# A gated graph-network stage rewritten as a program of its own, with three groups of rows in flight

## The edit

`node_phase("gate")` is replaced by a new function, `gate_phase()`. The bias is added to the target half alone (its other columns are zero). VectorE's order in step i becomes gate_input(i), evict(i-2), join(i-1), mix(i) and the two scale_shifts; ScalarE's becomes gate(i), evict(i-2), two square roots, mixed_norm(i), normalise(i-1), turned(i-1). `tmp`, `tm2` and the small tiles exist twice. VectorE evicts only the 64 columns of the target half; ScalarE evicts the other 192, of which 128 go into `keep` and 64 into a narrower `slab`, and each table row is stored in two pieces, from `slab` and from `keep`. The transposes start block by block, and the first four blocks' projections start before the other three are copied.

```diff
--- before.py
+++ after.py
@@ new function gate_phase @@
+        def gate_phase():
+            HF = F // 2
+            RING = 4
+            with Phase(nc) as cx:
+                L = "gate_"
+                hb = sb(L + "hb", [P, 2, GB, F], fp32, cx)
+                tmp = sb(L + "tmp", [P, 2, GB, F], fp32, cx)
+                tm2 = sb(L + "tm2", [P, 2, GB, F], fp32, cx)
+                gskip = sb(L + "gskip", [P, 2, GB, F], fp32, cx)
+                hT = sb(L + "hT", [P, GB * P], fp32, cx)
+                slab = sb(L + "slab", [P, 2, GB, HF], fp32, cx)
...
+                pA = ps(cx, L + "pA", [P, GB + 1, P])
+                pH = ps(cx, L + "pH", [P, 8, P])
+                pG = ps(cx, L + "pG", [P, RING, 4 * F])
...
+                with nc.Block() as block:
+                    @block.sync
+                    def _(sp):
+                        for g in range(GROUPS):
+                            sp.wait_ge(s_eva, (g + 1) * GB)
+                            sp.dma_start(rows_of(tab_ax, g, 0, HF), slab[:, g % 2]).then_inc(s_st[g % 2], 16)
+                            sp.dma_start(rows_of(tab_ax, g, HF, HF + F), of_group(keep, g)).then_inc(s_st[g % 2], 16)
+                        sp.wait_ge(s_st[0], 32 * ((GROUPS + 1) // 2))
+                        sp.wait_ge(s_st[1], 32 * (GROUPS // 2))
+                    @block.gpsimd
+                    def _(pool):
+                        def skip_part(g):
+                            if g >= 2:
+                                pool.wait_ge(s_z, g - 1)
+                            nc.gpsimd.tensor_tensor(gskip[:, g % 2], of_group(keep, g),
+                                                    wgs[:].unsqueeze(1).to_broadcast([P, GB, F]), ALU.mult
+                                                    ).then_inc(s_skip, 1)
+                        def affine(g):
+                            t = tm2[:, g % 2]
+                            for u in range(GB):
+                                pool.wait_ge(s_n1, g * GB + u + 1)
+                                nc.gpsimd.tensor_tensor(t[:, u, :], t[:, u, :], row_of["gamma"][:], ALU.mult
+                                                        ).then_inc(s_scaled, 1)
+                                if u >= 1:
+                                    pool.wait_ge(s_scaled, g * GB + u)
+                                    nc.gpsimd.tensor_tensor(t[:, u - 1, :], t[:, u - 1, :], row_of["beta"][:], ALU.add)
+                            pool.wait_ge(s_scaled, (g + 1) * GB)
+                            nc.gpsimd.tensor_tensor(t[:, GB - 1, :], t[:, GB - 1, :], row_of["beta"][:], ALU.add
+                                                    ).then_inc(s_affine, 1)
+                        skip_part(0)
+                        for g in range(GROUPS):
+                            if g + 1 < GROUPS:
+                                skip_part(g + 1)
+                            affine(g)
+                    @block.tensor
+                    def _(pe):
+                        def turn_sums(g):
+                            if g >= 1:
+                                pe.wait_ge(s_read, g)
+                            for u in range(GB):
+                                at = (g * GB + u) * P
+                                nc.tensor.matmul(pA[:, u, :], acc[:, at:at + P], ident[:], start=True, stop=True)
+                                last = nc.tensor.matmul(pA[:, GB, u:u + 1], acc[:, at:at + P], wgc[:, 0:1],
+                                                        start=True, stop=True)
+                            last.then_inc(s_sums, 1)
+                        def project(g):
+                            if g >= 1:
+                                pe.wait_ge(s_hT, 2 * g)
+                            for u in range(GB):
+                                pe.wait_ge(s_h, g * GB + u + 1)
+                                nc.tensor.transpose(pH[:, u, :], hb[:, g % 2, u, :], ident[:]).then_inc(s_ht, 1)
+                            for u in range(GB):
+                                n = g * GB + u
+                                if u == 0:
+                                    pe.wait_ge(s_hT, 2 * g + 1)
+                                if u == FIRST:
+                                    pe.wait_ge(s_hT, 2 * g + 2)
+                                if n >= RING:
+                                    pe.wait_ge(s_eva, n - RING + 1)
+                                nc.tensor.matmul(pG[:, n % RING, 0:2 * F], hT[:, u * P:(u + 1) * P], w_of["gate"][:],
+                                                 start=True, stop=True).then_inc(s_mm, 1)
+                        turn_sums(0)
+                        for i in range(GROUPS + 1):
+                            if i + 1 < GROUPS:
+                                turn_sums(i + 1)
+                            if i >= 1:
+                                project(i - 1)
+                    @block.scalar
+                    def _(ae):
+                        def gate(g):
+                            ae.wait_ge(s_z, g + 1)
+                            nc.scalar.activation(zgate[:, g % 2, :], z[:, g % 2, :], ACT.Sigmoid, bias=col[:, 1:2]
+                                                 ).then_inc(s_gate, 1)
+                        def deviation(g, k, var, std):
+                            ae.wait_ge(var, g + 1)
+                            nc.scalar.activation(rs[:, k, g % 2], rs[:, k, g % 2], ACT.Sqrt).then_inc(std, 1)
+                        def mixed_norm(g):
+                            ae.wait_ge(s_nb1, g + 1)
+                            for u in range(GB):
+                                nc.scalar.activation(tm2[:, g % 2, u, :], tmp[:, g % 2, u, :], ACT.Identity,
+                                                     scale=rs[:, 0, g % 2, u:u + 1], bias=nb[:, 0, g % 2, u:u + 1]
+                                                     ).then_inc(s_n1, 1)
+                        def normalise(g):
+                            ae.wait_ge(s_nb, g + 1)
+                            if g >= 2:
+                                ae.wait_ge(s_ht, (g - 1) * GB)
+                            for u in range(GB):
+                                nc.scalar.activation(hb[:, g % 2, u, :], x_nat[:, g * GB + u, :], ACT.Relu,
+                                                     scale=rs[:, 1, g % 2, u:u + 1], bias=nb[:, 1, g % 2, u:u + 1]
+                                                     ).then_inc(s_h, 1)
+                        def turned(g):
+                            ae.wait_ge(s_ht, g * GB + FIRST)
+                            if g >= 1:
+                                ae.wait_ge(s_mm, g * GB)
+                            nc.scalar.activation(hT[:, 0:FIRST * P].rearrange("p (u n) -> p u n", n=P), pH[:, 0:FIRST, :],
+                                                 ACT.Copy).then_inc(s_hT, 1)
+                            ae.wait_ge(s_ht, (g + 1) * GB)
+                            nc.scalar.activation(hT[:, FIRST * P:GB * P].rearrange("p (u n) -> p u n", n=P),
+                                                 pH[:, FIRST:GB, :], ACT.Copy).then_inc(s_hT, 1)
+                        def evict(g):
+                            if g >= 2:
+                                ae.wait_ge(s_st[g % 2], 32 * (g // 2))
+                            for u in range(GB):
+                                n = g * GB + u
+                                p = pG[:, n % RING, :]
+                                ae.wait_ge(s_evd, n + 1)
+                                nc.scalar.activation(keep[:, n, :], p[:, HF:HF + F], ACT.Copy)
+                                nc.scalar.activation(slab[:, g % 2, u, :], p[:, 0:HF], ACT.Copy).then_inc(s_eva, 1)
+                        for i in range(GROUPS + 2):
+                            if i < GROUPS:
+                                gate(i)
+                            if i >= 2:
+                                evict(i - 2)
+                            if 1 <= i <= GROUPS:
+                                deviation(i - 1, 1, s_var, s_std)
+                            if i < GROUPS:
+                                deviation(i, 0, s_var1, s_std1)
+                                mixed_norm(i)
+                            if 1 <= i <= GROUPS:
+                                normalise(i - 1)
+                                turned(i - 1)
+                    @block.vector
+                    def _(dve):
+                        c = Chain(dve, s_c)
+                        def variance(of, k, g, var):
+                            for u in range(GB):
+                                last = nc.vector.bn_stats(stats[:, k, u, :], of[:, u, :])
+                            c.link(last)
+                            nc.vector.memset(spacer[:], 0.0)
+                            for u in range(GB):
+                                last = nc.vector.bn_aggr(mv[:, k, u, :], stats[:, k, u, :])
+                            c.link(last)
```

(93 more changed lines are left out.)

## What the kernel has to compute

```python
# agg: attention sums of layer 0 by destination; skip = feat @ Ws + bs
g = sigmoid(concatenate([skip, agg, skip - agg]) @ Wg + bg)
rst = g * skip + (1.0 - g) * agg
rst = layernorm(rst) * gamma + beta
rst = where(rst >= 0, rst, alpha * rst)
x = x + rst
h = maximum(layernorm(x), 0.0)
# what layer 1 reads of h, projected once per node
#   h @ mlp_w1[:F]  (64 columns, the source half), h @ conv_w (128 columns),
#   h @ mlp_w1[F:] + mlp_b1 (64 columns, the target half)
```

## Where the time went without the edit

| | us |
|---|---|
| median of 3 runs | 6254.38 (6250.01 to 6258.38) |
| profiled execution, own time | 6252.73 |
| profiled execution, span | 6250.9 |
| gate stage, VectorE's first instruction starts | 1196.29 |
| gate stage, start of VectorE's last instruction | 1389.77 |
| next stage, VectorE's first instruction starts | 1394.94 |
| busy from 1196 to 1396: PE, DVE, ACT, POOL | 92.68, 115.09, 80.91, 55.42 |
| granted TensorE clock from 1196 to 1396 | 0.59 |

### Profiler output for the unedited kernel

One profiled execution on the slowest core, in us unless ns is written; L12 is line 12 of the kernel. 1 busy time (PEld: TensorE's weight loads), 2 busy tenths in 40 slices (PEclk: granted clock), 3 DMA queues, 4 the chain that ended last, 5 costly groups with the idle time before them and its releaser, 6 DMA issues. The chain is left out here.

```text
span 6250.9 us, 102183 instructions
## 1 busy us (share of the span) xinstructions
PE 4300.0 (69%) x29528; PEld 3344.3 (54%) x29528; DVE 3890.4 (62%) x13935; ACT 2827.8 (45%) x5453; POOL 4180.1 (67%) x4250
## 2 busy tenths in 40 slices
PE   5666666547777776666588888768888854555555
PEld 3666666536666666666444444544444444455444
DVE  5787777754444444998555555355555546666675
ACT  3888888543333333887300000100000047888885
POOL 2777777427777777544477777477777737777773
PEclk9888888756666666999799999879999965555556
DMA  4444444115555555664222222122222223333332
GB/s 137 132 133 134 133 134 134 52 38 149 153 154 153 153 152 140 194 187 143 54 58 58 58 58 58 52 54 58 58 58 58 56 57 82 83 82 84 83 83 57
DMA packets 405633, 617.41 MB, mean 99 GB/s; under 512 B 82382, under 2 KB 258338, under 8 KB 405106
## 3 DMA queue, kind: packets, MB, share of 16 engines
q0 software_dynamic: 155392, 347.47, 21.1%
q1 hardware_dynamic: 246450, 262.42, 15.0%
q10 hardware_dynamic: 3264, 0.99, 0.1%
HBM read 530.85 MB, written 79.70 MB: 98 GB/s over the span
## 5 line engine op out<-in xcount | busy, mean ns | idle before, releaser
L1186 POOL DMA_INDIRECT sum_rows<-tab_row,src_idx x1528 | 1479.4, 968 | 616.6 <-issue 463.2
L1229 PE MATMUL sum_pX<-sum_mask,sum_part 128*128 128x512 bf16 x4998 | 1149.2, 382 | 0.0
L635 POOL DMA_INDIRECT l_rows<-tab_qv,src_idx x832 | 792.4, 952 | 360.7 <-issue 249.5
L635 POOL DMA_INDIRECT l_rows<-tab_wh,src_idx x832 | 787.9, 947 | 345.1 <-issue 252.6
L374 POOL DMA_INDIRECT l_rows<-tab_ax,src_idx x832 | 832.8, 1001 | 276.9 <-issue 253.2
L1327 DVE TENSOR_TENSOR acc<-acc,sum_pA 128x128 f32 x1664 | 475.8, 286 | 850.1 <-PE sum_pA L1258 818.9
L1229 PEld LDWEIGHTS sum_pX<-sum_mask,sum_part 128*128 128x128 bf16 x4998 | 494.2, 99 | 522.0 <-issue 15.1
L678 PE MATMUL l_pA<-l_hotA,l_wrow 128*128 128x128 f32 x3328 | 651.3, 358 | 97.8 <-DVE acc L863 49.2
L1258 PE MATMUL sum_pA<-sum_hot,sum_rows 128*128 128x128 f32 x3056 | 461.8, 298 | 372.7 <-DMA sum_rows<-tab_row,src_idx 369.5
L1258 PEld LDWEIGHTS sum_pA<-sum_hot,sum_rows 128*128 128x128 f32 x3056 | 404.3, 204 | 514.7 <-issue 355.9
L678 PEld LDWEIGHTS l_pA<-l_hotA,l_wrow 128*128 128x128 f32 x3328 | 576.2, 261 | 116.7 <-ACT l_hotA L724 102.9
(11 more groups left out here) (297 smaller groups left out, 8725.1 us busy)
## 6 DMA issues: line engine op xcount, KB each, us to landing
l_line<-dst_at SPq DMA_DIRECT2D x312, 256.0 KB, 3.5
spill<-l_rows SPq DMA_DIRECT2D x104, 512.0 KB
sum_rows<-spill SPq DMA_DIRECT2D x104, 512.0 KB
sum_line<-src_lo SPq DMA_DIRECT2D x104, 256.0 KB
sum_rows<-tab_row,src_idx POOLq DMA_INDIRECT x1528
l_rows<-tab_qv,src_idx POOLq DMA_INDIRECT x832
l_rows<-tab_ax,src_idx POOLq DMA_INDIRECT x832
l_rows<-tab_wh,src_idx POOLq DMA_INDIRECT x832
```

Source lines behind the costliest of these rows:

```text
L635: nc.gpsimd.indirect_dma_start(rows[:, g % R, u, :], None, table, bass.IndirectOffsetOnAxis(src_idx[:, t:t + 1], 0)).then_inc(s_rows[g % R ...
L1186: nc.gpsimd.indirect_dma_start(rows[:, g % R, u, :], None, tab_row, bass.IndirectOffsetOnAxis(src_idx[:, t:t + 1], 0)).then_inc(s_rows[g % ...
L1229: last = nc.tensor.matmul(pX[:, k % 2, :], part[:, i, h, :], mask[:, step % MASKS, :], start=h == 0 and i == 0, stop=h == NB - 1 and i == 2)
```

## Measured

Change in run time: -0.52%.

| | before | after |
|---|---|---|
| median, us | 6256.88 (6250.01 to 6259.42, 5 runs) | 6224.71 (6218.27 to 6225.88, 5 runs) |
| profiled execution, own time, us | 6252.73 | 6225.64 |
| profiled execution, span, us | 6250.9 | 6223.8 |
| gate stage: VectorE's first instruction in it to its first in the next stage, us | 1196.29 to 1394.94: 198.65 | 1194.67 to 1362.92: 168.25 |

The ratio is 0.9948 (0.9934 to 0.9963): the change takes 32 us off, between 23 and 41. The stage is 30.4 us shorter in the traces; the rest of the two executions differs by 3.3 us the other way. It is read from one trace each, and the kernels' own times stand beside it.

The account below looks back on a forecast made before the run. The gate stage was taken as bound by a loop through all engines, 26.4 us a group. Savings of 13.5 and 7 less 5 gave 15.5 us; with a small clock share, 17 off 6254.4: 6237 us, between 6226 and 6247.

Parts of the forecast that it names:

- the clock's share: TensorE, projections: fewer gaps may raise its clock, worth up to 2 us a group, of which a small part was taken.
- The gate's wait goes and the projection becomes the loop: VectorE, gate stage: the 5.2 us wait goes, the projection hangs on the mix's end; groups take 23.4 instead of 26.4 us.
- The minimum takes 0.68 instead of 2.45 us: VectorE's join: it runs with GpSimd's wide multiply already over, so its minimum takes 0.68 instead of 2.45 us.
- No eviction between the first two groups saves 7 us: Between the first two mix ends: GpSimd, join, mix and shifts without eviction take 19.3 instead of 26.4 us.
- The eviction ends 12.8 us after the mix, because a block takes about 0.9 us at half clock: TensorE and VectorE: matmuls start near 6.5 us after the mix, about 0.9 us a block; eviction ends near 12.8.
- Mix and scale_shifts take 5.5 us: VectorE, end of each group: 4.3 us for the mix and 1.2 us for both scale_shifts.
- The late projection counts twice at the end and costs 5 us: After the last mix: the late projection counts twice, 29.6 instead of 24.7 us, which costs 5 us.
- The way that the forecast named to a slower kernel: TensorE: turned sums and transposes at half clock delay the projection about 4 us a group; groups 27.4 us, kernel 6257 us.

## Looking back

### Why the prediction was right in direction and too small

**The cause of the result.** The change saves 30.4 us in the gate stage (198.7 to 168.3 us), the measured 32 us of the kernel. Two of its parts make that. The first is the order: VectorE no longer stands 5.2 us in each group for a gate that ScalarE computes behind other work, and its wide minimum no longer runs beside GpSimd's wide multiply (0.68 instead of 2.45 us). With the order alone (and the double tiles that it needs) the stage took 186.1 us, 12.6 less than before. The second is the handoff by blocks, transposes during the normalisation and projections after the first copy: with the order of before and all the rest of the change the stage took 185.0 us, 13.7 less. Together they bring 30.4, 4 us more than the sum. In the old order what the handoff brings forward is the gate, which ScalarE computes behind both copies (1.8 us a group); in the new one it is the projection, which starts behind the first copy (2.4 us a group). The third part, taking 192 of the 256 columns of the eviction from VectorE (ScalarE, which copied 128 of them before as well, now copies all 192) and storing rows in two pieces, is nearly idle: with the eviction and store of before put back, the stage took 168.7 us and the kernel was still 28 us faster than before (ratio 0.9955, 0.9939 to 0.9972).

**Point by point.** The forecast was a saving of 17 us, 15.5 of it by a sum and 1.5 for a faster TensorE clock, with a range that ended at a saving of 28 us; the kernel took 32 us less. The mechanism was right and its largest miss is a size: the clock's share was put at 1.5 us and was about 10.

- *The gate's wait goes and the projection becomes the loop.* Right. In the changed kernel the mix waits for nothing, and VectorE waits 2.9 us for the first block of the projection. Starting the projection 2.4 us later, with the handoff by whole groups, cost 2.4 us a group and 17.8 us in the stage.
- *The minimum takes 0.68 instead of 2.45 us.* Right, in every group but the first, where GpSimd's multiply (at 1213.04, 2.07 us) still runs beside it and it takes 2.40 us.
- *No eviction between the first two groups saves 7 us.* It saved 8.1. The 19.3 us that the forecast gave this gap are not the sum of its terms: 6.4 us for GpSimd, 5.1 for the join, 4.3 and 1.2 make 17.0, or 18.8 with the minimum at 2.45 us. It took 18.3, with the minimum at 2.40.
- *The eviction ends 12.8 us after the mix, because a block takes about 0.9 us at half clock.* This is the step that failed: it came 10.7 to 12.3 us after, 11.4 on average. The first block arrived when it should (7.4 us after), but the six distances behind it were 0.64 us on average and not 0.9 (the starts of the evictions spanned 3.1 to 4.7 us). The clock's rise had been named, worth up to 2 us a group, and then given only 1.5 us in all. The kernel before projected four blocks, stood 5.9 us for ScalarE to empty the ring of banks, and projected three more, nearly all at a granted clock of 0.50. The changed kernel projects all seven in one run, since ScalarE evicts at once, and the clock rises inside it, behind two to six blocks. Worth 1.4 us a group, 7 us in the five middle gaps. What sets the moment of the rise stays open: the unbroken seven of the last group before took 5.98 us, nearly all at the lower level, and two kernels with extra products on TensorE did not move it ahead of the projection. So the lower level for all seven blocks, which the forecast used, is what the only such row of before showed.
- *Mix and scale_shifts take 5.5 us.* They took 4.9, as the two square roots on ScalarE are hidden behind VectorE's own work; 3 us in all over five groups.
- *The late projection counts twice at the end and costs 5 us.* It cost 1.5, of which 0.5 lie between the last eviction and the next stage (with the single store of before put back they are gone). From the end of the last mix to the last eviction the forecast had 29.6 us and the trace 25.6. Most of the 4.0 us are the clock again: the first of the two projections ended 1.4 us sooner than forecast, and the seven evictions of the second took 3.7 us where seven blocks 0.9 us apart take 5.4. The other 0.9 us can't be placed, since the forecast did not split up its 29.6 us.

Against a sum of 15.5 us these come to 1.1 on the first gap, 10.0 on the middle ones, 3.5 at the end and 0.3 at the start: 30.4. Of these 14.9 us about 10 are the clock in the projections, 7 in the middle and 3 at the end. The way that the forecast named to a slower kernel, turned sums and transposes queueing on TensorE until the projection is late by 4 us a group, did not come about: in the group whose mixed norm started at 1268.1 the turned sums ended at 1271.3, and the first transpose followed 0.16 us later. That is little slack, but there was some. (By its own terms, 1.0 us more on four gaps and 2.7 on the last, and the same 7 and 5 at the two ends, this way gives 6259 and not 6257.)

The Trainium skill, "VectorE: DVE Perf Modes", section "Mode 2×_2P — use both read ports for one tensor", says that an fp32 operation with one tensor source in SBUF may read it through both ports and so give two results a cycle. The trace agrees in direction: the minimum takes 0.68 us for the 896 elements a partition for which the operations with two tensors take 1.09. Beside GpSimd's multiply the same minimum took 2.40 to 2.49 us in every trace where it started within 0.2 us of it, and ended 0.5 us behind it; where no multiply ran it took 0.68. That the multiply is the reason is read from this pattern; no run moved the multiply alone.

### What to carry to other kernels

When a loop runs through several engines, follow it from one fixed moment of a group to the same moment of the next, and check for each new order which chain now closes it: taking out a wait of 5.2 us a group here brought only 12.6 us until the projection was handed over earlier as well. Work moved off an engine that waits for another's pace brings nothing, as the eviction showed, however busy that engine is on average. And where a change alters when TensorE works, forecast its products at both levels of the clock and let the range hold both: here a block took 0.85 us at one and 0.43 at the other, the groups came out in between and differed among themselves, and the one unbroken run of the kernel before (5.98 us) would have pointed at the slow end.

### What the runs showed of the hardware

TensorE can be busy all the time and stay at the lower clock. In the changed kernel's turned sums and transposes, by windows (columns: busy time of PE, PEld, DVE, ACT and POOL with instructions, granted clock, DMA share, GB/s):

```profile
1265.20:1271.30 6.10, 6.08 (x28) 5.99 (x28) 3.73 (x21) 3.40 (x10) 2.62 (x7) 0.50 0.00 0
1271.50:1274.10 2.60, 2.60 (x7) 1.19 (x7) 1.05 (x2) 2.59 (x7) 2.60 (x8) 0.50 0.00 0
```

In 8.7 us of it the clock stayed at 0.50; it rose only in the projection behind them. The Trainium skill, "TensorE: Matmul & The Clock Gate", section "What's actually happening", says that activity releases the throttle and idleness sets it again. The gap of 3.0 us after which the clock was at 0.50 in the kernel with thirty extra products agrees with the second half; the stretch above does not bear out the first, since the busy share was full and the clock stayed where it was.

The moment of the rise drifts against the group. The middle gaps of the changed kernel were 21.9, 21.2, 20.9, 20.7 and 22.3 us, and those with sixteen extra products 20.7, 22.3, 21.4, 20.9 and 20.7: nearly the same values in another order, falling and then springing back, with one more slow block or fewer each time. So a difference of up to 1.6 us between two groups of this stage says nothing about the code.
